# Norm, rounding and clipping of the first batch's attention output moved from the feed-forward stage into attention's last round

**Trace summary.** The page is one execution under the profiler, slowest core; times in us unless marked ns, Lnnn a source line. Parts: engine busy times, 40 slices in busy tenths (PEclk is TensorE's granted clock), DMA queues, the critical chain, the costliest instruction groups (busy, mean ns, idle before and its releaser), DMA issues. The chain is left out here.

```text
span 1077.8 us, 22664 instructions
## 1 busy us (share of the span) xinstructions
PE 930.0 (86%) x6178; PEld 811.2 (75%) x6178; DVE 799.7 (74%) x2315; ACT 735.9 (68%) x1651; POOL 610.6 (57%) x745
## 2 busy tenths in 40 slices
PE   7899999999999999999999849678753882499996
PEld 5578888888888998988888637568752662399995
DVE  7579989899898998988888798465458776244443
ACT  2278888888888998989989656235564552466663
POOL 2368878777676676755555364544572147244444
PEclk8889999999999999999999969799976885699998
DMA  9166666667566666665666031348926013444453
GB/s 308 38 184 182 177 179 181 177 175 199 156 189 198 179 190 179 192 205 165 192 175 199 28 133 42 115 147 270 320 86 196 21 69 133 107 77 78 76 82 45
DMA packets 110549, 162.83 MB, mean 151 GB/s; under 512 B 15993, under 2 KB 84089, under 8 KB 109402
## 3 DMA queue, kind: packets, MB, share of 16 engines
q1 hardware_dynamic: 99272, 142.16, 44.6%
q0 software_dynamic: 10560, 19.18, 7.8%
q10 hardware_dynamic: 594, 0.04, 0.0%
HBM read 110.63 MB, written 25.53 MB: 126 GB/s over the span
## 5 line engine op out<-in xcount | busy, mean ns | idle before, releaser
L2154 POOL TENSOR_SCALAR probs<-probs,inv_sum 128x1024 f32<-128x1024 f32 (+3 forms) x128 | 301.4, 2368 | 172.9 <-DVE inv_sum L2305 172.9
L2287 DVE TENSOR_TENSOR pT_lo<-t_ps,pT_hi 128x512 fp32r<-128x512 f32 (+1 forms) x320 | 202.8, 634 | 21.1 <-ACT pT_hi L2182 20.6
L2200 ACT ACTIVATE probs<-probs,neg_max 128x1025 f32<-128x1025 f32 (+7 forms) x256 | 197.6, 772 | 29.9 <-DVE neg_max L2265 28.6
L2369 PE MATMUL t_ps<-ident,probs 128*128 128x128 f32 x1152 | 180.3, 275 | 1.1 <-DVE pT_lo L2287 1.1
L2182 ACT ACTIVATE pT_hi<-t_ps 128x512 fp32r<-128x512 f32 (+1 forms) x320 | 175.3, 549 | 6.4 <-PE t_ps L2369 3.2
L2389 PE MATMUL o_ps<-pT_hi,values 128*128 128x256 f32 x576 | 174.8, 323 | 5.3 <-DVE pT_lo L2287 3.5
L2265 DVE CUSTOM_DVE_ANT_0 probs<-s_ps,bias_set,neg_null 128x512 f32<-128x512 f32 (+3 forms) x256 | 164.3, 642 | 4.5 <-PE s_ps L2338 2.8
L2369 PEld LDWEIGHTS t_ps<-ident,probs 128*128 128x128 f32 x1152 | 142.2, 141 | 31.3 <-DVE pT_lo L2287 3.1
L2390 PE MATMUL o_ps<-pT_lo,values 128*128 128x256 f32 x576 | 150.2, 280 | 0.0
L2337 PE MATMUL s_ps<-k_hi,q_hilo 128*128 128x512 f32 (+3 forms) x384 | 143.1, 373 | 4.7 <-DVE neg_max L2265 1.5
L2338 PE MATMUL s_ps<-k_lo,q_one 128*128 128x512 f32 (+3 forms) x384 | 134.4, 350 | 0.0
(11 more groups left out here) (348 smaller groups left out, 2135.3 us busy)
## 6 DMA issues: line engine op xcount, KB each, us to landing
bias_set<-bias_dram SPq DMA_DIRECT2D x16, 1024.0 KB, 5.4
bias_set<-bias_dram SPq DMA_DIRECT2D x16, 896.0 KB, 5.4
bias_set<-bias_dram SPq DMA_DIRECT2D x16, 768.0 KB, 4.9
bias_set<-bias_dram SPq DMA_DIRECT2D x16, 640.0 KB, 4.7
q_hilo<-q_hi SPq DMA_DIRECT2D x128, 64.0 KB, 2.0
q_hilo<-q_lo SPq DMA_DIRECT2D x128, 64.0 KB, 2.0
q_one<-q_hi SPq DMA_DIRECT2D x128, 64.0 KB, 2.0
bias_set<-bias_dram SPq DMA_DIRECT2D x16, 512.0 KB, 5.5
```

The source lines that it names most:

```text
L2154: last = pool.tensor_scalar(keys, keys, inv_sum[:, x.set, unit, h:h + 1], None, ALU.mult)
L2200: act.activation(p, p, ACT.Exp, scale=-1.0, bias=neg_max[:, x.set, row.unit, h:h + 1], accum_out=row_sum[:, x.set, row.unit, h:h + 1]).the ...
L2287: dve.tensor_tensor(pT_lo[n % 3][:, 0:count, :], t_ps[TURNS["slot", n] % 3][:, 0:2 * P * count].rearrange("p (n q) -> p n q", n=count), pT ...
L2369: last = pe.transpose(t_ps[at % 3][:, P * (2 * m + h):P * (2 * m + h) + P], probs_row(x, row, h)[:, 1 + P * (k + m):1 + P * (k + m) + P], ...
```

**Starting point.**

| | us |
|---|---|
| median of 3 runs | 1082.79 |
| lowest, highest | 1079.48, 1093.40 |
| profiled execution, its own time | 1079.54 |
| profiled execution, its span | 1077.8 |

**Task.**

```python
# x: 2 x 1024 x 256
def _L0_cond_ref(...):
    ...
    out = jnp.einsum('bhij,bjd->bhid', attn, v)
    out = out.transpose(0, 2, 1, 3).reshape(b, n, INNER)
    out = out @ Wo
    return layernorm(out, g_out)

def _L0_ffn_ref(x, weight):
    w_scale = jnp.mean(jnp.abs(weight)) + EPS
    w_quant = jnp.clip(jnp.round(weight / w_scale), -1.0, 1.0)
    a_scale = jnp.max(jnp.abs(x), axis=-1, keepdims=True) + EPS
    a_quant = jnp.round(jnp.clip(x / a_scale * 127.0, -128.0, 127.0))
    y = jnp.einsum('bsi,oi->bso', a_quant, w_quant)
    return y * (w_scale * a_scale / 127.0)

x = x + _L0_ffn_ref(_L0_cond_ref(x, ...), L0_ffn_weight)
x = x + _L1_ffn_ref(_L1_cond_ref(x, ...), ...)   # mixtures and second attention
```

**Modification.** For groups 0 and 1 the norm's statistics, centring, largest value, scales, rounding and clipping are done in place in `yacc`, in pieces: DVE takes one piece a slot in slots 284 to 303 and 300 to 319 of attention, POOL does one small power for each group, ACT rounds in two slots each. The feed-forward stage starts with groups 0 and 1 ready to be turned; its lists on DVE, ACT and POOL are rearranged, and groups 2 and 3 get a buffer each. The twelve products with the identity at PE's begin of the stage are gone. The power and shift constants are set up once, early in the program.

```diff
@@ -292,11 +294,14 @@
     with ExitStack() as st:
         spare = flat(yacc)[:, NT * D // 2:NT * D // 2 + SPARES * ROW].rearrange("p (n c) -> p n c", n=SPARES)
         shift = sbuf(st, "ff_shift", [P, 2])
-        stats = [sbuf(st, f"ff_stats{g}", [P, GROUP, 6]) for g in range(GROUPS)]
-        mv = [sbuf(st, f"ff_mv{g}", [P, GROUP, 2]) for g in range(GROUPS)]
-        rstd, a_scale, a_inv, z_scale, out_scale = ([sbuf(st, f"ff_{n}{g}", [P, GROUP]) for g in range(GROUPS)]
-                                                    for n in ("rstd", "a_scale", "a_inv", "z_scale", "out_scale"))
-        v = [room[:, GROUP * D * i:GROUP * D * (i + 1)].rearrange("p (t d) -> p t d", t=GROUP) for i in range(VBUFS)]
+        stats = [None] * EARLY + [sbuf(st, f"ff_stats{g}", [P, GROUP, 6]) for g in range(EARLY, GROUPS)]
+        mv = [None] * EARLY + [sbuf(st, f"ff_mv{g}", [P, GROUP, 2]) for g in range(EARLY, GROUPS)]
+        rstd, a_scale, a_inv = ([None] * EARLY + [sbuf(st, f"ff_{n}{g}", [P, GROUP]) for g in range(EARLY, GROUPS)]
+                                for n in ("rstd", "a_scale", "a_inv"))
+        z_scale, out_scale = (done + [sbuf(st, f"ff_{n}{g}", [P, GROUP]) for g in range(EARLY, GROUPS)]
+                              for n, done in (("z_scale", early.z_scale), ("out_scale", early.out_scale)))
+        v = [yacc[:, GROUP * g:GROUP * (g + 1), :] for g in range(EARLY)] + [
+            room[:, GROUP * D * i:GROUP * D * (i + 1)].rearrange("p (t d) -> p t d", t=GROUP) for i in (2, 0)]
         above, more = (room[:, VBUFS * GROUP * D + BT * E * E * i:VBUFS * GROUP * D + BT * E * E * (i + 1)].rearrange(
             "p (t e f) -> p t e f", e=E, f=E) for i in range(2))
         table_room = room[0:1, GROUP * D:GROUP * D + 3 * ROUTED * E]
...
             pool.memset(shift[:, 0:1], ROUND)
             pool.memset(shift[:, 1:2], -ROUND).then_inc(shift_set, 1)
-            power(0)
             routed_low(0)
-            power(1)
+            power(2)
             routed_low(1)
             shared_low(0)
-            power(2)
             routed_low(2)
+            power(3)
             routed_low(3)
             routed_low(4)
             shared_low(1)
-            power(3)
             zero_spare()
...
-                wait(dve, z_turned, 2 * (g - VBUFS + 1))
                 for t in range(GROUP):
-                    last = dve.scalar_tensor_tensor(v[g % VBUFS][:, t, :], yacc[:, GROUP * g + t, :], mv[g][:, t, 0:1], g_out[:],
+                    last = dve.scalar_tensor_tensor(v[g][:, t, :], yacc[:, GROUP * g + t, :], mv[g][:, t, 0:1], g_out[:],
                                                     ALU.subtract, ALU.mult)
                 last.then_inc(v_ready, 1)
...
-            moments(0)
-            centre(0)
-            largest(0)
-            scales(0)
-            moments(1)
-            centre(1)
-            largest(1)
-            clip(0)
             moments(2)
-            scales(1)
-            residual(0, 0)
             centre(2)
             largest(2)
-            clip(1)
+            residual(0, 0)
+            scales(2)
             moments(3)
-            scales(2)
             residual(0, 1)
             centre(3)
             residual(1, 0)
+            largest(3)
             clip(2)
-            largest(3)
             residual(1, 1)
             scales(3)
...
             routed_high(0)
-            quantise(0, 0)
+            turned_z(0, 0)
+            turned_z(0, 1)
             shared_high(0)
             routed_high(1)
-            quantise(0, 1)
-            turned_z(0, 0)
+            turned_z(1, 0)
             routed_high(2)
-            quantise(1, 0)
-            turned_z(0, 1)
-            quantise(1, 1)
+            quantise(2, 0)
+            turned_z(1, 1)
+            quantise(2, 1)
             shared_high(1)
             routed_high(3)
             routed_high(4)
-            turned_z(1, 0)
             routed_high(5)
-            turned_z(1, 1)
-            quantise(2, 0)
-            quantise(2, 1)
             turned_x(0, 0)
             turned_x(0, 1)
             high(0, 0)
...
-            idle_products(pe, ident, x_ps[:], 12)
             turn_z(0, 0)
             product(0, 0)
             turn_z(0, 1)
...
+class EarlyNorm:
+
+
+    GROUPS = 2
+
+    def __init__(self, sbuf, st):
+        self.power = sbuf(st, "power", [P, 4])
+        self.shift = sbuf(st, "en_shift", [P, 1])
+        self.z_scale, self.out_scale = ([sbuf(st, f"en_{n}{g}", [P, GROUP]) for g in range(self.GROUPS)] for n in ("z_scale", "out_scale"))
...
+        NORM_AT = [NS - UNIT_SLOTS + 4, NS - UNIT_SLOTS + 20]
+        POWERS_AT = [(at + 5) // SLOTS_A_STEP + 1 for at in NORM_AT]
...
+                def early_power(e):
+                    pool.wait_ge(norm_var, e + 1)
+                    pool.tensor_tensor(norm_scale[e][:], norm_scale[e][:], norm.power[:], ALU.pow).then_inc(norm_rstd, 1)
...
+                    if g in POWERS_AT:
+                        early_power(POWERS_AT.index(g))
...
+                def quantise_early(e, half):
+                    rows = yacc[:, GROUP * e:GROUP * (e + 1), :]
+                    act.wait_ge(norm_scaled, e + 1)
+                    for t in (2 * half, 2 * half + 1):
+                        last = act.activation(rows[:, t, :], rows[:, t, :], ACT.Identity, scale=norm.z_scale[e][:, t:t + 1], bias=norm.shift[:, 0:1])
+                    if half:
+                        last.then_inc(norm_rounded, 1)
...
+                    for e in range(norm.GROUPS):
+                        if n - NORM_AT[e] in (16, 17):
+                            quantise_early(e, n - NORM_AT[e] - 16)
...
+                def normalise_early(e, piece):
+                    stats, mv, rstd, a_scale, a_inv, z_scale, out_scale = (
+                        t[e] for t in (norm_stats, norm_mv, norm_scale, norm_a_scale, norm_a_inv, norm.z_scale, norm.out_scale))
+                    rows = yacc[:, GROUP * e:GROUP * (e + 1), :]
+                    done = 7 * e
+                    if piece < 4:
+                        if piece == 0:
+                            dve.wait_ge(y_out, len(ROUNDS) - 1)
+                        last = dve.bn_stats(stats[:, piece, :], rows[:, piece, :])
+                        if piece == 3:
+                            last.then_inc(norm_step, 1)
+                    elif piece == 4:
+                        dve.wait_ge(norm_step, done + 1)
+                        for t in range(GROUP):
+                            last = dve.bn_aggr(mv[:, t, :], stats[:, t, :])
+                        last.then_inc(norm_step, 1)
+                    elif piece == 5:
+                        dve.wait_ge(norm_step, done + 2)
+                        dve.tensor_scalar(rstd[:], mv[:, :, 1], EPS, None, ALU.add).then_inc(norm_var, 1)
+                    elif piece < 10:
+                        t = piece - 6
+                        last = dve.scalar_tensor_tensor(rows[:, t, :], rows[:, t, :], mv[:, t, 0:1], inputs.g_out[:], ALU.subtract, ALU.mult)
+                        if t == 3:
+                            last.then_inc(norm_step, 1)
+                    elif piece == 10:
+                        dve.wait_ge(norm_step, done + 3)
+                        dve.tensor_reduce(a_scale[:], rows, AX.X, ALU.max, apply_absolute_value=True).then_inc(norm_step, 1)
+                    elif piece == 11:
+                        dve.wait_ge(norm_step, done + 4)
+                        dve.wait_ge(norm_rstd, e + 1)
+                        dve.tensor_tensor(a_scale[:], a_scale[:], rstd[:], ALU.mult).then_inc(norm_step, 1)
+                    elif piece == 12:
+                        dve.wait_ge(norm_step, done + 5)
+                        dve.tensor_scalar(a_scale[:], a_scale[:], 1e-8, None, ALU.add).then_inc(norm_step, 1)
+                    elif piece == 13:
+                        dve.wait_ge(norm_step, done + 6)
+                        dve.reciprocal(a_inv[:], a_scale[:])
+                        dve.tensor_scalar(out_scale[:], a_scale[:], inputs.w_scale127[:, 0:1], None, ALU.mult).then_inc(norm_step, 1)
+                    elif piece == 14:
+                        dve.wait_ge(norm_step, done + 7)
+                        dve.scalar_tensor_tensor(z_scale[:], a_inv[:], 127.0, rstd[:], ALU.mult, ALU.mult).then_inc(norm_scaled, 1)
+                    elif piece == 19:
+                        dve.wait_ge(norm_rounded, e + 1)
+                        dve.tensor_scalar(rows, rows, ROUND + 127.0, ROUND - 128.0, ALU.min, ALU.max)
...
                         if h:
                             invert(x, row)
+                    for e in range(norm.GROUPS):
+                        if 0 <= n - NORM_AT[e] < 20:
+                            normalise_early(e, n - NORM_AT[e])
```

(64 more changed lines are left out.)

**Forecast.** PE was taken to be busy almost throughout attention, with DVE and ACT nearly full, and DVE to set the pace at the feed-forward stage's begin. -11.5 + 8 = -3.5 us from 1082.8 gave 1079.0 us, range 1070 to 1089.

**Effect.**

| | before | changed |
|---|---|---|
| median, us (20 runs each) | 1081.81 | 1089.94 |
| lowest to highest, us | 1077.53 to 1093.40 | 1085.99 to 1097.86 |
| profiled execution, its own time, us | 1079.54 | 1086.93 |
| its span, us | 1077.8 | 1085.1 |

The account below looks back on a forecast made before the run.

Parts of the forecast that it names:

- The price in attention: Attention's last 36 slots: 13.9 us more DVE work and 4.3 us of ACT roundings make attention 8 us longer.
- The first residual near 10 us after the stage's begin: Feed-forward stage's begin: the first residual, at 633.57 before, comes near 627.5, held by the first weights' load landing at 624.24.
- 11 to 12 us won by the second residuals: Feed-forward stage: of 13.9 us taken off DVE plus about 2 us of slower centring, 11 to 12 us are won there.
- The same 11.5 us counted as won at the stage's end: Feed-forward stage: the sum enters the gain at the second residuals as -11.5 us for the whole stage.
- weights and scatters may swallow part: Feed-forward stage's later waits, for weights and scatters, may take part of the 3.5 us gain; no size given.
- The slower centring beside POOL: Feed-forward stage: DVE's centring runs slower beside POOL; about 2 us of this was counted towards the gain.
- The identity products: nothing.: Feed-forward stage's begin on PE: removing the twelve identity products costs nothing, as PE waits there anyway.
- The named way to the other side: Whole kernel: almost each added microsecond lengthens attention (+14), the stage gives back only 6, 1091 us; no separate chance given.

**Why the prediction was wrong.**

The forecast was a kernel 3.5 us faster, from 8 us paid in attention and 11.5 us won in the feed-forward stage. The changed kernel is 0.67% slower (interval 0.4 to 0.94%), 1089.94 us against 1081.81 us.

**The main cause.** The moved work costs 8.4 us where it went, and the feed-forward stage gives back 2.2 us up to the begin of the mixture. Attention's last 36 slots take 62.5 us instead of 54.1 us; without any early work there, and everything else of the change kept, they take 54.2 us and the kernel 1081.69 us (ratio to before 0.9991, interval 0.9958 to 1.0024). So freed of its price the change is worth 0.42% at most. (That kernel leaves out the first batch's norm and computes other values; that its later stages take as long as before is not shown.)

**The price in attention: right in size, in part by luck.** The prediction set 13.9 us of VectorE work against gaps of 14%, some 8 us, and counted 8 us; 8.4 us were measured. The moved work kept VectorE busy for 10.6 us there (57.76 less 47.13), less than 13.9, which had been taken from starts and so held the waits between dependent operations. But the gaps took in little of it: VectorE's idle time fell from 7.0 to 4.8 us. The two misses offset each other. With ScalarE's roundings alone in attention the slots took 2.0 us more, so by subtraction 6.4 us come with VectorE's and GpSimd's share. TensorE, 96% busy before, then waited more for the low parts of the probabilities: 5.3 us against 2.7.

**The first residual near 10 us after the stage's begin: right.** It was held by the first weights' load (8.34 us of waiting on ScalarE) and came at 9.9 us instead of 16.3. VectorE idled 5.04 us, as forecast some 4.

**11 to 12 us won by the second residuals: right there.** The second half of group 0 came at 14.8 us after the begin instead of 26.9 (639.32 less 624.54, and 644.20 less 617.26), 12.2 us sooner; the second half of group 1 came 10.4 us sooner (22.3 against 32.7 us).

**The same 11.5 us counted as won at the stage's end: this step failed.** The sum took the lead at the residuals for the lead of the stage, with only a hedge that weights and scatters may swallow part. The lead was 12.2 us at group 0's second residual, 10.4 us at group 1's, 4.7 us where VectorE began the low parts of the split rows, 3.2 us at the first row scattered to an expert and 2.2 us at the mixture's begin. Where the last 1.0 us went is not shown. Two leaks were in none of the terms:

- VectorE against GpSimd. With the groups earlier, the scales of group 3 fell into a stretch where GpSimd works without a gap. Two operations on four elements a partition took 3.33 and 2.09 us, and the whole of the scales 6.5 us instead of 0.87: 5.7 us, the whole of the fall from 10.4 to 4.7 us. The slower centring beside POOL, about 2 us of which the prediction counted as won, moved to group 3, where it took 4.08 us instead of 1.66. With GpSimd's work beside the scales shrunk, the scales took 0.87 us again, the low parts began 5.9 us earlier, and the mixture 3.4 us earlier. In the kernel's time this is not shown as the difference between the two kernels: the same shrinking gained 0.36% in the changed kernel and 0.38% in the one before. The Trainium skill, SBUF — State Buffer, section "SBUF: two separate sides", says that VectorE's instructions in a two-port mode and GpSimd's share one pair of ports that one of them holds for a whole instruction while the other fully blocks. The trace agrees that the wait is for whole instructions; here one VectorE instruction waited not for one but until two of GpSimd's, back to back, had passed.
- TensorE's clock. In the changed kernel it was granted 0.50 (the 1.2 GHz level) in the stage's first 22 us, in which TensorE was busy for 10.2 of 22.5 us, and again in most of the twelve products of the shared experts that follow the first low parts. These took 4.6 us instead of the 3.0 us before, where the clock was at 1.00 (2.4 GHz), and the way from the low parts to the scatter took 12.2 us instead of 10.7. The first sixteen products of the gates also ran at the low level, 3.42 us against 1.85 us before, but VectorE came to them 3.9 us after their end, so they did not delay the scatter. With only ScalarE's roundings left of the early work they happened to take 1.93 us, and the scatter came at 42.5 us, no earlier than the 41.8 us of the changed kernel. With GpSimd's work shrunk they still took 3.42 us, and VectorE waited 1.93 us for them. With identity products in TensorE's gaps as well they took 1.85 us and the mixture began 98.3 us after the stage's begin instead of 107.4 before. The kernel then took 1081.66 us, as the kernel before within the interval (ratio 0.9956 to 1.0017): a lead of 9.1 us paid for the 8.4 us of attention, and no more, in a kernel that leaves out part of GpSimd's work. The clock is not the change's alone: the kernel before, with its identity products, also stood at 0.50 for 20 us ahead of its products of the gates, and with GpSimd's work shrunk it ran them in 3.42 us.

**"The identity products: nothing."** Put back alone, they moved the first scatter 1.1 us earlier and the mixture not at all (105.4 against 105.2 us); the kernel's ratio was 1.0024 (0.9988 to 1.0059). That they are worth nothing is neither shown nor refuted in time. In the form of eighteen products placed in the gaps, such products were needed for the lead of 9.1 us.

**The named way to the other side** (almost each moved microsecond lengthens attention, 14 us, and the stage gives back 6; 1091 us) came near the time but not for its reasons: attention paid 8.4, and the stage gave back 2.2.

The two marks make 6.2 us of a measured difference whose interval is 4 to 10 us. At the mixture's begin the profiled executions stand 5.1 us apart, at their ends 7.3 us. Whether these last 2.2 us are the change's is not shown: from the mixture's begin to the end the eight profiled kernels took between 353.1 and 360.0 us, and from the mixture's begin to the second attention's first norm alone between 90.9 and 95.4 us, though none of them differs there in its instructions.

**What to carry to other kernels.**

Work moved from a stage with gaps on other engines into one where VectorE, ScalarE and TensorE are 87 to 96% busy was paid almost in full at once here: 10.6 us of VectorE's and 4.1 us of ScalarE's time made the stretch 8.4 us longer. Do not count on the gaps of nearly full engines. The gain must be followed to the stage's end and not to the next residual: an earlier start can make the stage collide with other work (here GpSimd's weight splitting), or meet another level of TensorE's clock. Ask of each slow instruction whether anyone waits for it before calling it a cause. Take the price out in one run (the moved work left out) before tuning where it stands.

**What the runs showed of the hardware.**

- A VectorE operation on 128x4 elements, 0.17 us long elsewhere, took 3.33 us beside two GpSimd operations of 1.83 and 1.64 us in a row. A reciprocal between two such operations took its usual 0.18 us in the same stretch.
- With the identity products put back, TensorE's granted clock was 0.50 in the first 3 us of the twelve back-to-back identity products (6.9 us in all) and 1.00 in their last 3.8 us. It was 1.00 in the 9.7 us behind them, in which TensorE was busy for 4.30 us, and 0.50 at the logits 15 us after their end. In the kernel with GpSimd quiet, with the twelve products one step later and six more in the later gaps, it stayed at 1.00 up to the logits and past them.
